# Attention and mixture-of-experts block on one core: one mask product a half, one transposition of the maxima a unit, and gate logits in four column strips

## The chip, the cores and the metric

The kernel runs on one core of one Trainium2 chip. The metric is the device time of one execution in microseconds (us), the median of the runs. Engines are called as in the profile: PE is TensorE's matmul stream, PEld its weight loads, DVE is VectorE, ACT is ScalarE, POOL is GpSimd, and SP issues most of the DMAs.

## The reference

The input x has 8 batches of 512 tokens of width 256. The program computes

```
x = x + attention(layernorm(x))      # 16 heads of width 16, causal, softmax over the keys
x = x + ffn(layernorm(x))            # 16 experts, top 2, plus a shared expert
```

For the attention, Q, K and V are products with 256x256 weights, the logits are Q K^T / 4 with later keys set to minus infinity, and the heads' results go through W_O. The ffn takes gate logits of each token for 16 experts, one more logit for the weight of the shared expert (17 in all), chooses the two best experts of each token, and adds the shared expert's output times a sigmoid.

## The kernel before, in words

The program has two parts. The attention part handles the batches in turns; the second part (from about 440 us on) ranks the tokens by expert, gathers them, and runs the experts. The change touches only the attention part.

Softmax needs the greatest logit of each query before the exponential. So each batch does the product of Q and K twice. In the first pass (step "max") PE makes logits with queries on the partitions, adds the causal mask by further small products into the same PSUM bank, and DVE reduces each row to its negated maximum in `neg_max` (L685). Step "mT" transposes these maxima into rows (L825), ACT copies them to `max_row` (L588), and two DMAs on SP's queue (L345) put them into a spare row of the Q stack. In the second pass (step "S", L806) the products K Q then come out with the maximum already subtracted, ACT takes the exponential (L604), POOL sets the masked part of the diagonal blocks to zero (L467), and step "PV" (L817) multiplies with V in four column strips of 32.

A batch has two units of eight heads. A unit's heads are stacked in two halves of 64 rows each (Q and K as parts of a split into high and low), so products of the two halves run side by side in PE. The first pass of a unit is eleven jobs (`MAX_JOBS`): eight with one head a half, two with two, one with four. Each job fills two PSUM banks, one a half. Its mask is made of four small bf16 products (L790): a half has only 64 rows, and the mask of 128 queries is written as 64 queries at a time, so each half gets a product over 128 key columns and one over 64, times the heads of the job.

Step "L" makes the gate logits of a batch that is one turn older: for each 128 tokens and each 128 of the width, the transposed tokens `x2T` are the stationary operand and the 17 gate columns the moving one (L893), eight products in each of two steps; DVE copies them out (L713).

What runs when is written out by hand in the list `TURN`; every engine goes through the same list in order and takes its own part of each step. A step of the list takes the next PSUM bank of eight in turn and waits until the step that had it eight places earlier was emptied (by DVE for "max", by ACT's exponential for "S"). The other waits that matter here: step "Q" waits until DVE has made `x_lower` (L647) after ACT's copy `xT_hi` (L560); step "O" waits for `oT_lo` (L647); "PV" waits for POOL's masks of its group; the first "S" of a unit waits for the maxima's DMAs. On SP's queue the maxima's DMAs are queued between the writes and reads of the Q and K stacks of the next batch.

At the start, POOL writes the constants (`ident`, `ident_rows`, `mask_rows`), PE waits for 13 of these steps, and SP loads the gate weights after the other weights.

Of the kernel before, what the change touches and what calls it, by code (L numbers as in the profile page):

```python
# [5 lines left out]
P = 128  # L6
B, S, D = 8, 512, 256
# [4 lines left out]
HU = 8  # L12
# [7 lines left out]
NEG = -1.0e30  # L20
# [30 lines left out]
for g in range(GROUPS):  # L51
# [24 lines left out]
def steps_of_turn(it):  # L76

    steps = []
    for kind, offset, *rest in TURN:
# [6 lines left out]
        else:  # L86
# [5 lines left out]
              "O": "dve", "x2T": "act", "L": "dve"}  # L92
# [100 lines left out]
def build_attention(nc, ctx, ident, stacks, projected, w_lo, x_lower, rows_held, heads_held, x, wq, wk, wv, wo, gates, shared_up, shared_down, logits_all, top, index,  # L193
# [15 lines left out]
    gates_sb = sb("gates_sb", [P, DK, LOGITS], f32)  # L209
    ident_rows = sb("ident_rows", [P, HALVES, P], bf16)  # L210
# [27 lines left out]
    neg_max = [sb(f"neg_max{u}", [P, TB, HU], f32) for u in range(UNITS)]  # L238
    max_rows_of = sb("max_rows_of", [QUADRANT * (UNITS - 1) + HU, S], f32r)
    max_row = [max_rows_of[u * QUADRANT:u * QUADRANT + HU] for u in range(UNITS)]  # L240
# [15 lines left out]
    weights_in, gates_in = [sem(f"weights_in{n}") for n in range(4)], sem("gates_in")  # L256
    w_hi_made, w_lo_made = sem("w_hi_made"), sem("w_lo_made")
# [54 lines left out]
    def _(sp):  # L312
# [102 lines left out]
        sp.dma_start(gates_sb[:, :, :], gates).then_inc(gates_in, 16)  # L415
# [17 lines left out]
    def _(pool):  # L433
# [56 lines left out]
        chain.step(pool.memset(ident_rows[:, :, :], 0.0))  # L490
        chain.step(pool.memset(mask_rows[:, 0, :], 0.0))
        chain.step(pool.memset(mask_rows[:, 1, :], NEG))
# [8 lines left out]
        select(ident_rows[:, 0, :], ALU.not_equal, 1.0, 0, -1, 1)  # L501
        select(ident_rows[:, 1, :], ALU.not_equal, 1.0, ROWS, -1, 1)
        select(mask_rows[:, 0, :], ALU.is_ge, NEG, 0, -1, 1)
        select(mask_rows[:, 1, :], ALU.is_gt, 0.0, ROWS, 1, -1)
        chain.wait()
        select(ident_rows[:, 1, :], ALU.not_equal, 1.0, -ROWS, -1, 1)
        select(mask_rows[:, 1, :], ALU.is_ge, 0.0, -ROWS, 0, 1)
# [1197 lines left out]
```

## Time and profile before

| | |
|---|---|
| median of 3 runs | 773.57 us (771.24 to 773.67) |
| span of the profiled execution | 768.6 us |
| PE busy | 698.2 us, 91% |
| DVE busy | 523.6 us, 68% |
| ACT busy | 400.9 us, 52% |
| POOL busy | 330.9 us, 43% |
| attention part, about | 0 to 440 us |
| one turn in the middle | 47.0 us |

The span is measured from the first to the last instruction of the profiled execution; a run's time holds some microseconds more around it. Busy times of PE are unions of matmuls whose ends are modelled, so a high share alone doesn't say that PE is the limit.

### The profile page before, as it was taken

To read this page: it belongs to the slowest core of one execution; us is meant where nothing else is said; L and a number is where in the kernel's file an instruction comes from. 1 tells how busy PE (TensorE), PEld (TensorE's weight loads), DVE (VectorE), ACT (ScalarE), POOL (GpSimd) and SP (SyncE) were. 2 spreads that over 40 slices of the span, in tenths; PEclk is the share of its full clock that TensorE was granted. 3 is DMA by queue.
4 is the path that set the end of the run, shared out by engine and by line. 5 is a ranking of instruction groups with operands and counts; after the bars stand their busy time and mean duration, and the time that the engine had idled before them with its cause. 6 is when DMAs were issued, how large, how long until landed. Compare 5 with 4: busy or idle time off the path is not lost. (4 is left out here: it accounts for less than half of the span.)

```text
span 768.6 us, 16584 instructions
## 1 busy us (share of the span) xinstructions
PE 698.2 (91%) x5906; PEld 555.8 (72%) x5906; DVE 523.6 (68%) x1158; ACT 400.9 (52%) x779; POOL 330.9 (43%) x678
## 2 busy tenths in 40 slices
PE   3589999999999999999999687999899999899992
PEld 3456576676767667676656586888699999798882
DVE  4387788887888888787853678456655555438874
ACT  3126667566675757757666415334556666512330
POOL 5205445273552725525283327777300000067774
PEclk9789999999999999999999979999899999999997
DMA  4958577576875758847433297656446556378764
GB/s 131 320 202 305 195 273 244 208 247 243 302 262 188 257 205 302 276 169 241 153 112 108 85 387 239 213 188 209 158 139 190 187 186 193 112 231 266 255 222 134
DMA packets 100398, 164.02 MB, mean 213 GB/s; under 512 B 7648, under 2 KB 74208, under 8 KB 96096
## 3 DMA queue, kind: packets, MB, share of 16 engines
q1 hardware_dynamic: 94176, 146.18, 56.3%
q0 software_dynamic: 6144, 16.79, 6.6%
q8 instruction: 50, 0.82, 0.4%
q14 instruction: 28, 0.23, 0.1%
HBM read 86.66 MB, written 76.02 MB: 212 GB/s over the span
## 5 line engine op out<-in xcount | busy, mean ns | idle before, releaser
L685 DVE TENSOR_REDUCE neg_max<-ps_w 128x1 f32<-128x512 f32 (+3 forms) x352 | 202.7, 633 | 43.7 <-PE ps_w L790 43.5
L604 ACT ACTIVATE probs<-ps_w 128x512 f32<-128x512 f32 x320 | 165.3, 617 | 10.1 <-PE ps_w L806 10.0
L435 POOL TENSOR_TENSOR pool_scratch<-minus_half 1x1 f32<-1x1 f32 x190 | 34.8, 183 | 232.2 <-ACT probs L604 199.4
L1202 POOL DMA_INDIRECT ex<-yg_dram,slots x64 | 64.9, 1014 | 150.2 <-DMA yg_dram<-y 131.0
L467 POOL TENSOR_SCALAR_AFFINE_SELECT probs<-probs 128x256 f32<-128x256 f32 (+1 forms) x224 | 93.8, 430 | 0.0
L1190 POOL DMA_INDIRECT xg_dram<-srow,slots x64 | 70.7, 1104 | 32.7 <-issue 19.2
L1233 ACT ACTIVATE rows_held<-ps_f 128x512 f32<-128x512 f32 (+1 forms) x42 | 25.0, 596 | 110.4 <-PE ps_f L190 110.4
L817 PE MATMUL ps_w<-probs,v_aug 128*32 128x512 f32 (+3 forms) x1024 | 77.2, 443 | 0.3 <-DVE logits_all L713 0.3
L188 PE MATMUL ps_f<-stacks 128*128 128x512 f32 x154 | 61.6, 400 | 4.1 <-DVE rows_held L1433 4.1
L817 PEld LDWEIGHTS ps_w<-probs,v_aug 128*32 128x32 f32 x1024 | 31.2, 111 | 41.1 <-issue 32.7
L190 PE MATMUL ps_f<-stacks 128*128 128x512 f32 x154 | 60.5, 393 | 0.0
L189 PE MATMUL ps_f<-x_lower,stacks 128*128 128x512 f32 x154 | 60.4, 392 | 0.0
L188 PE MATMUL ps_f<-stacks,heads_held 128*128 128x256 f32 (+1 forms) x192 | 57.3, 298 | 0.9 <-ACT y L1269 0.9
L612 ACT ACTIVATE o_raw<-ps_w 128x512 f32<-128x512 f32 x32 | 19.4, 605 | 74.0 <-PE ps_w L817 74.0
L189 PE MATMUL ps_f<-w_lo,heads_held 128*128 128x256 f32 (+1 forms) x192 | 55.9, 291 | 0.0
L190 PE MATMUL ps_f<-stacks,heads_held 128*128 128x256 f32 (+1 forms) x192 | 55.7, 290 | 0.0
L1433 DVE TENSOR_TENSOR rows_held<-ps_f,rows_held 128x512 f32<-128x512 f32 (+1 forms) x42 | 29.0, 691 | 38.6 <-ACT rows_held L1233 38.3
L790 PE MATMUL ps_w<-mask_rows,ident_rows 64*128 64x128 bf16 (+2 forms) x704 | 53.2, 229 | 0.0
L188 PE MATMUL ps_f<-ex,stacks 128*128 x160 | 49.6, 310 | 2.4 <-DVE x_lower L1471 2.4
L782 PE MATMUL ps_w<-stacks 64*128 64x256 f32 (+3 forms) x256 | 41.3, 376 | 9.5 <-DMA stacks<-qk_dram 9.1
L189 PE MATMUL ps_f<-ex,stacks 128*128 x160 | 46.1, 288 | 0.0
L190 PE MATMUL ps_f<-ex,x_lower 128*128 x160 | 46.0, 287 | 0.0
(187 smaller groups left out, 1768.0 us busy)
## 6 DMA issues: line engine op xcount, KB each, us to landing
qk_dram<-projected SPq DMA_DIRECT2D x96, 256.0 KB, 6.2
stacks<-qk_dram SPq DMA_DIRECT2D x16, 1024.0 KB, 7.4
heads_held<-qk_dram SPq DMA_DIRECT2D x12, 1024.0 KB, 6.4
xg_dram<-zeros SPq DMA_DIRECT2D x20, 512.0 KB, 10.6
srow<-xg_dram SPq DMA_DIRECT2D x40, 256.0 KB, 2.9
ex<-experts SPq DMA_DIRECT2D x4, 1536.0 KB, 14.8
yg_dram<-projected SPq DMA_DIRECT2D x20, 256.0 KB, 2.2
yg_dram<-y SPq DMA_DIRECT2D x20, 256.0 KB, 2.2
```

What stands on the lines that cost most here:

```text
L188: pe.matmul(out, s_hi, m_hi, start=start, stop=False)
L189: pe.matmul(out, s_hi, m_lo, start=False, stop=False)
L190: return pe.matmul(out, s_lo, m_hi, start=False, stop=stop)
L435: ticks = Ticks(pool, pool_ticks, lambda: pool.tensor_tensor(out=pool_scratch[:, 0:1], in0=minus_half[0:1, 0:1], in1=minus_half[0:1, 0:1], ...
L467: masked = pool.affine_select(out=diagonal, in_=diagonal, compare_op=ALU.is_ge, fill=0.0, base=0, pattern=[[0, number], [1, P]], channel_m ...
L604: act.activation(probs[:, g, p * PAIR + half * BANK:p * PAIR + (half + 1) * BANK], ps_w[:, plan.bank(kind, which, half), :], ACT.Exp).then ...
L685: dve.tensor_reduce(out=neg_max[u][:, qt, first:first + len(heads)], in_=bank[:, 0:len(heads) * width].rearrange("p (h n) -> p h n", h=len ...
L782: pe.matmul(outs[half][:, i * width:(i + 1) * width], q_st[u][b % 2][rows, slot, qt * P:(qt + 1) * P], k_st[u][b % 2][rows, slot, 0:width] ...
L790: made = pe.matmul(blocks, ident_rows[rows, part, :], mask_rows[rows, part, first:P].unsqueeze(1).to_broadcast([ROWS, len(heads), P - first]),
L817: made = pe.matmul(out[hh * STRIP:(hh + 1) * STRIP, kt * P:S], v_aug[b % 2][:, kt, group * GH + hh, :], probs[:, g, pair * PAIR + col:pair ...
L1190: pool.indirect_dma_start(out=xg_rows, out_offset=bass.IndirectOffsetOnAxis(ap=slots[:, c, n:n + 1], axis=0), in_=srow[:, b % 2, t, :], in ...
L1202: pool.indirect_dma_start(out=back[:, m, c, :], out_offset=None, in_=yg_rows, in_offset=bass.IndirectOffsetOnAxis(ap=slots[:, c, m:m + 1], ...
```

## The change

Three parts of the attention part change.

First, the mask. One row of the 64 of a half now masks a pair of queries, 2r and 2r+1. The row's keys after 2r+1 hold -2^126 and key 2r+1 holds -2^50; the stationary side has 1 for query 2r and 2^-76 for query 2r+1. For the odd query the products are then -2^50 and -2^-26. So one product of 128 key columns for each half covers all 128 queries, and a job has two mask products instead of four.

Second, the maxima. `neg_max` is laid out by head and then block of queries, so all 32 columns of a unit are transposed at once into 32 partitions of 128 columns. ACT copies 32x128 instead of 8x512, and each of the two DMAs has 16 pieces of 512 bytes instead of 4 of 2 KB.

Third, the logits. The gates, padded with zeros to 32 columns, are the stationary operand. Step "G" makes eight products of 128 token columns, four at a time in four column strips; ACT copies the bank to `logits_T`; step "L", which follows later in the list, transposes it back in one product, and DVE copies the 17 columns of four blocks at once. "G" stands one job later than the first "L" stood, just ahead of a "PV", and "L" stands where the second one stood.

At the start POOL has 9 select steps in four rounds instead of 8 in three, and one memset fewer; DVE clears `gates_sb` first, and SP waits for that ahead of the gates' load.

```diff
-    ("S", 0, 0, 1, 4), ("moments_x", 2), ("max", 1, 0, 0), ("mT", 0, 1), ("oT", 0, 0), ("W", 7, 2), ("L", -1, 0), ("W", 7, 3),
-    ("max", 1, 0, 1), ("PV", 0, 1), ("max", 1, 0, 2), ("S", 0, 1, 0, 0), ("S", 0, 1, 0, 1), ("L", -1, 1), ("U", 8, 6), ("max", 1, 0, 3),
+    ("S", 0, 0, 1, 4), ("moments_x", 2), ("max", 1, 0, 0), ("mT", 0, 1), ("oT", 0, 0), ("W", 7, 2), ("W", 7, 3),
+    ("max", 1, 0, 1), ("G", -1, 0), ("PV", 0, 1), ("max", 1, 0, 2), ("S", 0, 1, 0, 0), ("S", 0, 1, 0, 1), ("L", -1, 0), ("U", 8, 6), ("max", 1, 0, 3),
...
-                             max_row[u][half * SLOTS_U:(half + 1) * SLOTS_U, :].bitcast(f32)).then_inc(max_row_in[u], 16)
+                             max_row[u][half * SLOTS_U * TB:(half + 1) * SLOTS_U * TB, :].bitcast(f32)).then_inc(max_row_in[u], 16)
...
+        sp.wait_ge(gates_cleared, 1)
+        sp.dma_start(gates_sb[:, :, 0:LOGITS], gates).then_inc(gates_in, 16)
...
-                act.activation(max_row[u][:, :], bank[0:HU, :], ACT.Copy).then_inc(freed["act"], 1)
+                act.activation(max_row[u][:, :], bank[0:HU * TB, 0:P], ACT.Copy).then_inc(freed["act"], 1)
...
+            elif kind == "G":
+                if which[0]:
+                    act.wait_ge(freed["dve"], plan.freed("L", (which[0] - 1, 0))[1])
+                act.activation(logits_T[:, :], bank[:, 0:P], ACT.Copy).then_inc(freed["act"], 1)
...
-                dve.tensor_copy(logits_all[:, b * TB + 2 * n:b * TB + 2 * n + 2, :],
-                                bank[:, 0:2 * LOGITS].rearrange("p (t e) -> p t e", t=2)).then_inc(freed["dve"], 1)
+                b = which[0]
+                dve.tensor_copy(logits_all[:, b * TB:(b + 1) * TB, :],
+                                bank[:, 0:P].rearrange("p (t e) -> p t e", t=TB)[:, :, 0:LOGITS]).then_inc(freed["dve"], 1)
...
-            for queries in range(HALVES):
-                first = queries * ROWS
-                for half, out in enumerate(outs):
-                    rows, part = slice(half * ROWS, (half + 1) * ROWS), queries ^ half
-                    blocks = out[:, 0:len(heads) * width].rearrange("p (h n) -> p h n", h=len(heads))[:, :, width - P + first:width]
-                    made = pe.matmul(blocks, ident_rows[rows, part, :],
-                                     mask_rows[rows, part, first:P].unsqueeze(1).to_broadcast([ROWS, len(heads), P - first]),
-                                     start=False, stop=queries == HALVES - 1)
+            for half, out in enumerate(outs):
+                rows = slice(half * ROWS, (half + 1) * ROWS)
+                blocks = out[:, 0:len(heads) * width].rearrange("p (h n) -> p h n", h=len(heads))[:, :, width - P:width]
+                pe.matmul(blocks, query_rows[rows, :], mask_rows[rows, half, :].unsqueeze(1).to_broadcast([ROWS, len(heads), P]),
+                          start=False, stop=True).then_inc(work_ready, 1)
...
-            for t in range(TB):
-                made = pe.transpose(out[0:HU, t * P:(t + 1) * P], neg_max[u][:, t, :], ident[:, :])
-            made.then_inc(work_ready, 1)
+            pe.transpose(out[0:HU * TB, 0:P], neg_max[u][:, :, :].rearrange("p h t -> p (h t)"), ident[:, :]).then_inc(work_ready, 1)
...
+            elif kind == "G":
+                pe.wait_ge(freed["act"], plan.freed("x2T", (which[0], 1))[1])
                 out = bank_for(kind, which)
-                for t in (2 * which[1], 2 * which[1] + 1):
-                    for k in range(DK):
-                        made = pe.matmul(out[:, (t % 2) * LOGITS:(t % 2 + 1) * LOGITS], x2T[:, k, t * P:(t + 1) * P], gates_sb[:, k, :],
+                for k in range(DK):
+                    for t in range(TB):
+                        made = pe.matmul(out[t * STRIP:(t + 1) * STRIP, 0:P], gates_sb[:, k, :], x2T[:, k, t * P:(t + 1) * P],
                                          start=k == 0, stop=k == DK - 1)
                 made.then_inc(work_ready, 1)
+            elif kind == "L":
+                pe.wait_ge(freed["act"], plan.freed("G", which)[1])
+                out = bank_for(kind, which)
+                pe.transpose(out[:, 0:P], logits_T[:, :], ident[:, :]).then_inc(work_ready, 1)
```

## Rows read from the trace of the kernel before

**Rows 1.** Busy times of the whole span, from the page.

```profile
PE 698.2 (91%) x5906; PEld 555.8 (72%) x5906; DVE 523.6 (68%) x1158; ACT 400.9 (52%) x779; POOL 330.9 (43%) x678
```

**Rows 2.** Busy time by stretch: stretch, length, busy of each engine, PEclk, DMA.

```profile
96.40:143.40 47.00, 46.25 (x482) 32.35 (x480) 38.50 (x95) 30.31 (x59) 22.50 (x66) 1.00 0.72 248
...
374.00:396.00 22.00, 19.52 (x185) 13.43 (x183) 16.79 (x38) 14.04 (x28) 12.99 (x32) 0.92 0.17 52
```

**Rows 3.** Groups of instructions by line: count, busy us, mean ns, idle before.

```profile
L685 DVE TENSOR_REDUCE neg_max<-ps_w 128x1 f32<-128x512 f32 (+3 forms) x352 | 202.7, 633 | 43.7 <-PE ps_w L790 43.5
...
L790 PE MATMUL ps_w<-mask_rows,ident_rows 64*128 64x128 bf16 (+2 forms) x704 | 53.2, 229 | 0.0
...
L893 PE MATMUL ps_w<-gates_sb,x2T 128*128 128x17 f32 x128 | 16.1, 259 | 0.0
...
L825 PE MATMUL ps_w<-ident,neg_max 128*8 128x128 f32 x64 | 9.6, 272 | 3.5 <-DVE neg_max L685 3.4
...
L588 ACT ACTIVATE max_rows_of<-ps_w 8x512 fp32r<-8x512 f32 x16 | 9.4, 587 | 9.3 <-PE ps_w L825 9.1
```

**Rows 4.** Weight loads in order of time: start, length, instructions merged.

```profile
157.65 0.12 PEld L790 LDWEIGHTS ps_w<-mask_rows,ident_rows 64*128 64x128 bf16 x4 [0.15 <-issue]
157.72 0.19 PEld L806 LDWEIGHTS ps_w<-stacks 64*128 64x128 f32 x2
```

**Rows 5.** Matmuls in order of time, from three places of one turn.

```profile
195.88 0.39 PE L188 MATMUL ps_w<-w_hi,oT_hi 128*128 128x256 f32 x1
...
211.89 0.60 PE L825 MATMUL ps_w<-ident,neg_max 128*8 128x128 f32 x4
212.33 0.60 PE L873 MATMUL ps_w<-ident,o_raw 128*128 128x128 f32 x4
212.76 0.96 PE L893 MATMUL ps_w<-gates_sb,x2T 128*128 128x17 f32 x8
213.66 0.50 PE L782 MATMUL ps_w<-stacks 64*128 64x512 f32 x2
...
214.19 2.36 PE L817 MATMUL ps_w<-probs,v_aug 128*32 128x512 f32 x32
...
216.86 0.71 PE L806 MATMUL ps_w<-heads_held,k_st 64*128 64x512 f32 x4
217.50 1.06 PE L893 MATMUL ps_w<-gates_sb,x2T 128*128 128x17 f32 x8
...
222.39 0.50 PE L188 MATMUL ps_w<-xT_hi,w_hi 128*128 128x512 f32 x1 [0.67 <-DVE x_lower L647]
```

**Rows 6.** DVE in order of time, in the same turn.

```profile
186.12 4.61 DVE L685 TENSOR_REDUCE neg_max<-ps_w 128x1 f32<-128x384 f32 x8 [1.43 <-PE ps_w L790]
...
194.42 1.28 DVE L647 SCALAR_TENSOR_TENSOR oT_lo<-ps_w,oT_hi 128x512 fp32r<-128x512 f32 x2
```

**Rows 7.** ACT in order of time, in the same turn.

```profile
216.62 0.60 ACT L612 ACTIVATE o_raw<-ps_w 128x512 f32<-128x512 f32 x1 [3.15 <-PE ps_w L817]
217.44 3.04 ACT L604 ACTIVATE probs<-ps_w 128x512 f32<-128x512 f32 x6 [0.22 <-PE ps_w L806]
220.41 1.09 ACT L560 ACTIVATE xT_hi<-ps_w 128x512 fp32r<-128x512 f32 x2
```

**Rows 8.** POOL in order of time, at the start and in the same turn.

```profile
6.82 0.18 POOL L435 TENSOR_TENSOR pool_scratch<-minus_half 1x1 f32<-1x1 f32 x1 [2.59 <-DVE mean_var L642]
...
213.08 0.62 POOL L467 TENSOR_SCALAR_AFFINE_SELECT probs<-probs 128x512 f32<-128x512 f32 x1
```

**Rows 9.** SP's issue of the maxima's two DMAs in the same turn.

```profile
213.49 1.30 SPq L345 DMA_DIRECT2D heads_held<-max_rows_of  x2
```

**Rows 10.** DMA issues of the page: KB each, median us to landing.

```profile
yg_dram<-projected SPq DMA_DIRECT2D x20, 256.0 KB, 2.2
```

**Rows 11.** Busy time by stretch, columns as in rows 2, around a fall of the clock.

```profile
385.00:388.40 3.40, 2.00 (x23) 1.12 (x22) 3.36 (x12) 2.15 (x5) 2.53 (x7) 1.00 0.00 0
388.40:391.80 3.40, 3.40 (x29) 1.56 (x24) 2.04 (x5) 0.00 (x0) 3.40 (x6) 0.51 0.00 0
```

More of the change, by code:

```diff
@@ L19 @@
 EPS = 1e-5
-NEG = -1.0e30
+MASK_LATER = -2.0 ** 126
+MASK_NEXT = -2.0 ** 50
+ODD_QUERY = MASK_NEXT / MASK_LATER
 SCALE = float(DH) ** -0.5
@@ L91 @@
 EMPTIED_BY = {"xT": "dve", "fT": "dve", "Q": "dve", "K": "dve", "max": "dve", "mT": "act", "V": "act", "oT": "dve", "oTT": "dve",
-              "O": "dve", "x2T": "act", "L": "dve"}
+              "O": "dve", "x2T": "act", "G": "act", "L": "dve"}
 SPLIT_STEPS = ("xT", "fT", "Q", "K", "oTT")
@@ L208, in build_attention @@
     w_hi = sb("w_hi", [P, 4, DK, D], f32r)
-    gates_sb = sb("gates_sb", [P, DK, LOGITS], f32)
-    ident_rows = sb("ident_rows", [P, HALVES, P], bf16)
+    gates_sb = sb("gates_sb", [P, DK, STRIP], f32)
+    logits_T = sb("logits_T", [P, P], f32)
+    query_rows = sb("query_rows", [P, P], bf16)
     mask_rows = sb("mask_rows", [P, HALVES, P], bf16)
@@ L237, in build_attention @@
     const_rows = probs[0:P // PARTS, 1, 0:2 * SLOTS_U * S].rearrange("p (op n) -> p op n", op=2)
-    neg_max = [sb(f"neg_max{u}", [P, TB, HU], f32) for u in range(UNITS)]
-    max_rows_of = sb("max_rows_of", [QUADRANT * (UNITS - 1) + HU, S], f32r)
-    max_row = [max_rows_of[u * QUADRANT:u * QUADRANT + HU] for u in range(UNITS)]
+    neg_max = [sb(f"neg_max{u}", [P, HU, TB], f32) for u in range(UNITS)]
+    max_rows_of = sb("max_rows_of", [UNITS * HU * TB, P], f32r)
+    max_row = [max_rows_of[u * HU * TB:(u + 1) * HU * TB] for u in range(UNITS)]
     o_raw = sb("o_raw", [P, 2, S], f32)
@@ L256, in build_attention @@
     weights_in, gates_in = [sem(f"weights_in{n}") for n in range(4)], sem("gates_in")
+    gates_cleared = sem("gates_cleared")
     w_hi_made, w_lo_made = sem("w_hi_made"), sem("w_lo_made")
@@ L489, in _ @@
         chain.step(pool.memset(ident[:, :], 0.0))
-        chain.step(pool.memset(ident_rows[:, :, :], 0.0))
-        chain.step(pool.memset(mask_rows[:, 0, :], 0.0))
-        chain.step(pool.memset(mask_rows[:, 1, :], NEG))
+        chain.step(pool.memset(query_rows[:, :], 0.0))
+        chain.step(pool.memset(mask_rows[:, :, :], MASK_LATER))
         chain.wait()
@@ L500, in _ @@
         select(ident[:, :], ALU.not_equal, 1.0, 0, -1, 1)
[L501 to L504, printed above, removed]
+        for half in range(HALVES):
+            select(mask_rows[:, half, :], ALU.is_gt, 0.0, half * P, 1, -2)
+        select(query_rows[:, :], ALU.not_equal, 1.0, 0, -1, 2)
         chain.wait()
-        select(ident_rows[:, 1, :], ALU.not_equal, 1.0, -ROWS, -1, 1)
-        select(mask_rows[:, 1, :], ALU.is_ge, 0.0, -ROWS, 0, 1)
+        for half in range(HALVES):
+            select(mask_rows[:, half, :], ALU.not_equal, MASK_NEXT, half * P - 1, 1, -2)
+        select(query_rows[:, :], ALU.not_equal, ODD_QUERY, 1, -1, 2)
         chain.wait()
-        select(mask_rows[:, 1, :], ALU.is_ge, NEG, ROWS, -1, 1)
+        select(query_rows[:, :], ALU.not_equal, 1.0, -P, -1, 2)
+        chain.wait()
+        select(query_rows[:, :], ALU.not_equal, ODD_QUERY, 1 - P, -1, 2)
         pool.wait_ge(moments_done[0], 1)
@@ L684, in step @@
                 width, first = (qt + 1) * P, half * SLOTS_U + heads[0]
-                dve.tensor_reduce(out=neg_max[u][:, qt, first:first + len(heads)],
+                dve.tensor_reduce(out=neg_max[u][:, first:first + len(heads), qt],
                                   in_=bank[:, 0:len(heads) * width].rearrange("p (h n) -> p h n", h=len(heads)),
@@ L711, in step @@
             elif kind == "L":
-                b, n = which
-                dve.tensor_copy(logits_all[:, b * TB + 2 * n:b * TB + 2 * n + 2, :],
-                                bank[:, 0:2 * LOGITS].rearrange("p (t e) -> p t e", t=2)).then_inc(freed["dve"], 1)
+                b = which[0]
+                dve.tensor_copy(logits_all[:, b * TB:(b + 1) * TB, :],
+                                bank[:, 0:P].rearrange("p (t e) -> p t e", t=TB)[:, :, 0:LOGITS]).then_inc(freed["dve"], 1)
             elif kind == "R":
-                dve.wait_ge(freed["dve"], plan.freed("L", (which, 1))[1])
+                dve.wait_ge(freed["dve"], plan.freed("L", (which, 0))[1])
                 for t in range(which * TB, (which + 1) * TB):
@@ L728, in split_weights @@
                                       in1=weight_view(w_hi[:, n, k], n, u).bitcast(f32), op=ALU.subtract).then_inc(w_lo_made, 1)
+        dve.memset(gates_sb[:, :, :], 0.0).then_inc(gates_cleared, 1)
         step("moments_x", 0)
```

6 lines of the change are left out of this document (removed).

## The prediction

> **What bounds the kernel now.** I read the page's busy shares first [rows 1]: PE leads with 91% of the span, DVE has 68%. A share over the whole span is an average, so the next view is the busy time by stretch [rows 2]. In a turn of the middle (47.0 us) PE is busy 46.25 us, DVE 38.50, ACT 30.31, and the clock is at its upper level, 2.4 GHz. Five turns in a row look like this one. So what PE no longer does is a gain as long as nobody else stands in the way, and DVE with 8.5 us left is the next in line. The groups by line [rows 3] size what the change touches: the mask products are busy 53.2 us, the logits 16.1 us, the transpositions of the maxima 9.6 us. Then I read the order of time in one turn, engine by engine [rows 4 to 9], for one question: at which places does PE already start the moment another engine lets it?
>
> **What PE saves, in a turn.** Mask: in a job of one head, the weights of the four mask products begin to load at 157.65 and those of the next product at 157.72 [rows 4]. The next weights can go in only when the second pair has started, so the second pair costs 0.07 us. Its columns grow with the heads: I take 0.12 us for two heads and 0.15 for four. A unit has 8 x 0.07 + 2 x 0.12 + 0.15 = 0.95 us, a turn 1.9. The upper bound is 0.07 a head, 16 x 0.07 x 2 = 2.2; the lower one is half of that, 1.1, if most of the second pair lies beside a load.
>
> Maxima: four transpositions go from 211.89 to 212.33, 0.11 each [rows 5]. Three of four go, in two units: 0.66. The wider weights (32 columns for 8) lie beside other work, since L873 with 128 columns in the same rows has the same 0.6 us for four.
>
> Logits: the first eight products take 212.76 to 213.66, 0.90; the second eight have a length of 1.06 against 0.96, so 1.0 [rows 5]. 1.90 go. What comes: eight products of 128 columns in four strips. L817 streams 2 x (512 + 384 + 256 + 128) columns in four strips in at most 2.36 us, 0.9 ns a column, so 256 columns are 0.24 us; I take 0.3. If the strips don't run side by side, it is eight times 0.11, 0.9 us. "L" is one transposition, 0.11, with its entry 0.15. Net 1.45, lower bound 0.85.
>
> PE thus saves 1.9 + 0.66 + 1.45 = 4.0 us of 47.0 in a turn.
>
> A rule speaks against the strips. The Trainium skill (TensorEngine Tiling (Array Packing), Tiling Modes, Key Properties) says that a change of tiling mode drains TensorE. By it a step with a mode of its own would pay twice; from the last mask products to L817 and back I would put some 0.2 us each by these rows, 0.4 in a turn, and the saving would be 3.6. But "G" stands directly ahead of "PV", which has the same 128x32 strips, so no mode is added; the trace of before shows that neighbour but not "G" itself.
>
> **What of it arrives.** I cut the turn where PE waits for somebody.
>
> Stretch A, from DVE's start at 186.12 to the start of "O" at 195.88. DVE works without a pause worth naming from 186.12 to 195.70, where `oT_lo` ends (194.42 + 1.28) [rows 6], and "O" begins 0.18 us later [rows 5]. DVE's work isn't changed. Gain: 0. PE's saving there (six jobs and an "mT", about 0.9 us) becomes waiting.
>
> Stretch B, "O" to the job ahead of the next "PV": PE sets the pace. Three jobs with two, one and one head: 0.12 + 0.07 + 0.07 = 0.25. Two more jobs ahead of "PV" gain nothing, since "PV" needs the bank that DVE empties for the first of them.
>
> Stretch C, that "PV" to "Q" at 222.39. Here PE would save most: 1.3 us ahead of the second "PV" (at 214.19) and 1.1 behind it. But the second "PV" needs POOL's mask, done at 213.08 + 0.62 = 213.70 [rows 8], and that follows exponentials which ACT runs without pause after the first "PV". So "PV" comes 0.45 earlier, not 1.3. One job behind it gives 0.07. From 217.44 ACT is busy without pause to 221.50 (3.04, then the two copies `xT_hi`) [rows 7], DVE makes `x_lower` from them, and "Q" starts at its end with 0.67 us of idle PE before [rows 5]. So the saving of the second "L", 0.85 us, is lost behind ACT. Gain: 0.5.
>
> Stretch D, "Q" to the next A: PE sets the pace, four jobs of one head, 0.27.
>
> A turn gains 0.25 + 0.5 + 0.27 = 1.0 us; the five middle ones 5.1. The first turn has no logits of an older batch, but PE waits less for ACT there, and part of it runs at half the clock, where a product saved counts double: 1.4, and 0.2 ahead of it. The turn from 331.6 to 374 has no "Q" and "K": 0.7. From 374 to 396 PE is busy 19.52 of 22.00 and waits for DVE and ACT [rows 2]: 0.1. In the tail the maxima reach "S" 0.3 us earlier; the last logits end while DVE still works on the shared expert, so their saving is covered: 0.3 in all. Sum: 5.1 + 1.4 + 0.2 + 0.7 + 0.1 + 0.3 = 7.8 us.
>
> **Edits that I cost at nothing.** ACT's copy of the maxima falls from 0.587 us [rows 3] to something under it, and ACT's new copy for "G" lies in its idle 3.15 us ahead of 216.62 [rows 7]; uncovered it would be at most 0.59 us a turn. "L" waits for this copy; behind it in PE's queue would be a job and the exponentials' products, but a "PV" of 2.3 us lies between "G" and "L". Only in the last turn do the two stand next to each other, and there DVE is the later one. DVE saves a copy of 0.19 us a turn in a stretch where ACT binds. POOL's additional round at the start (some 0.6 us) lies in its idle 2.59 us [rows 8]; DVE's memset lies before its first data. Uncovered, the two are under 1 us once.
>
> The maxima's DMAs: issued at 213.49 in 1.30 us, and "S" starts at 216.86 [rows 5, 9]. They now have more and smaller pieces. The nearest row is a 256 KB write that lands in 2.2 us [rows 10]: by it the second lands at 214.1 + 2.2 = 216.3, from which 0.3 for the shorter copy come off; the new start of "S" is 216.3. Cost 0, at the other end 0.5 us in a turn.
>
> **Rivals.**
> 1. Everything arrives: 4.0 us in each of some 7.3 turns, 29 us, 744. For it: PE busy 46.25 of 47.0. Against it: the three waits of A and C, which already end 0.2 us, 0.5 us and nothing ahead of PE. Half arrives: 759.
> 2. The other side, the clock. PE's savings become pauses: ahead of "Q" 0.67 + about 1.0 us within a few microseconds. From 385.0 to 388.4 PE was busy 2.00 of 3.40, and the clock then fell from 2.4 to 1.2 GHz for 3.4 us, in which PE was busy throughout [rows 11]. One such fall costs up to 1.7 us. Once in each of seven turns it costs 11.9 against 7.8 gained: +4.1, 777.7. It decides from five falls on. Against it: PE would have about 1.7 us of pauses where 1.4 brought the fall, but spread over 5 us. The Trainium skill (TensorE: Matmul & The Clock Gate, Part 1) says that the clock is put down when PE is too little busy; the trace agrees at 388.4, and by that rule this rival's 777.7 would stand.
> 3. The maxima land late: by 1.5 us instead of 0.5 or less, C loses its gain and 0.5 more: about 1.0 x 7, which leaves 772.8, no change.
> 4. The pauses are filled otherwise or other costs eat the gain (strips one after another, drains): no difference, 772.5.
>
> **The numbers.** The profiled execution has a span of 768.6 us; minus 7.8 it is 760.8. The median of the runs is 773.57, 5.0 us above that span, so 765.8. About 0.3% (2.3 us) is what a measurement here can tell from no change. Chances: forecast 0.50, with its own range 761 to 770 (up to three falls of the clock, or a stretch that gives twice as much); half or all of PE's saving 0.18; clock 0.14; late maxima 0.08; nothing left 0.10. From these: faster by over 0.3% 0.70 (forecast and rival 1, plus a little), the same 0.17, slower 0.13. The range to 8 in 10 leaves out the full saving below and the worst of the clock above: 756 to 776.
>
> **What would show it.** PE's busy time in a middle turn falls by about 4 us while the turn shortens by about 1 to 46.0; the idle time ahead of "Q" grows from 0.67 to about 1.6 us; PE waits for `oT_lo` about 0.9 us ahead of "O"; "PV" waits for POOL's mask; DVE's idle time on L685 falls from 43.5 us to some 36. L790 has 352 matmuls, the logits 64 and 8 instead of 128. The prediction is wrong if the turn is shorter than 45 us (then the waits I call binding moved with PE), if the clock row shows falls in the middle turns, or if "S" waits for the maxima's DMA.

## The result, and the profile after

The changed kernel takes 768.8 us (median of 20 runs, 763.63 to 771.08), the kernel before 771.25 (20 runs on the same chip, 769.15 to 774.76; its first three, shown earlier, had a median of 773.57). The ratio with its 95% interval is 0.9958 [0.9944, 0.9973]. By it the change is faster by 0.42% or 3.2 us (the two medians alone lie 2.45 us apart), where 7.8 us were forecast; the time forecast was 765.8 us. The profiled execution has a span of 768.3 us, against 768.6 before, and its run took 770.05, among the longest of the 20.

The first line of the page after, which answers to [rows 1], and the busy time of one middle turn, which answers to the first of [rows 2]:

```profile
PE 683.4 (89%) x5513; PEld 535.9 (70%) x5514; DVE 522.2 (68%) x1151; ACT 397.4 (52%) x787; POOL 331.1 (43%) x678
```

```profile
142.70:188.80 46.10, 44.03 (x431) 29.95 (x431) 38.31 (x94) 29.84 (x60) 22.55 (x66) 1.00 0.73 252
```

PE is busy 14.8 us less in all, and 2.2 us less in a middle turn, which is 46.1 us long. The groups by line, which answer to [rows 3] (count, range in ns as min/median/max in the second fence):

```profile
L695 DVE TENSOR_REDUCE neg_max<-ps_w 128x1 f32<-128x512 f32 (+3 forms) x352 | 202.5, 632 | 42.0 <-PE ps_w L799 41.0
L823 PE MATMUL ps_w<-probs,v_aug 128*32 128x512 f32 (+3 forms) x1024 | 80.2, 456 | 2.1 <-POOL probs L472 2.1
L799 PE MATMUL ps_w<-mask_rows,query_rows 64*128 64x128 bf16 (+2 forms) x352 | 46.1, 256 | 0.0
```

```profile
L896 PE MATMUL ps_w<-x2T,gates_sb x128: 272/273/298, 118.8 to 434.8; 128*32 128x128 f32 x128
L902 PE MATMUL ps_w<-ident,logits_T x8: 327/328/329, 122.9 to 435.9; 128*128 128x128 f32 x8
L830 PE MATMUL ps_w<-ident,neg_max x16: 269/269/273, 53.4 to 392.5; 128*32 128x128 f32 x16
```

The counts of the mask and of "L" are as promised; the records split each of the 64 products of "G" in two. DVE's idle time ahead of its reductions fell by 1.7 us only, not by 7.5: the forecast of that row was wrong. "PV" (L823) now waits for POOL's mask 2.1 us in all; before, its idle time was 0.3 us, none of it for POOL. Matmuls in order of time at the places of [rows 5], one turn:

```profile
190.77 1.09 PE L764 MATMUL ps_w<-ident,o_tok 128*128 128x128 f32 x8 [0.46 <-DVE o_tok L704]
...
194.17 0.36 PE L190 MATMUL ps_w<-w_hi,oT_hi 128*128 128x256 f32 x1
...
209.73 0.27 PE L830 MATMUL ps_w<-ident,neg_max 128*32 128x128 f32 x1
209.86 0.63 PE L877 MATMUL ps_w<-ident,o_raw 128*128 128x128 f32 x4
...
210.92 0.64 PE L896 MATMUL ps_w<-x2T,gates_sb 128*32 128x128 f32 x16
211.79 2.36 PE L823 MATMUL ps_w<-probs,v_aug 128*32 128x512 f32 x32 [0.23 <-POOL probs L472]
...
215.07 0.33 PE L902 MATMUL ps_w<-ident,logits_T 128*128 128x128 f32 x1
215.34 0.44 PE L793 MATMUL ps_w<-stacks 64*128 64x384 f32 x2
...
219.90 0.50 PE L190 MATMUL ps_w<-xT_hi,w_hi 128*128 128x512 f32 x1 [1.28 <-DVE x_lower L657]
```

From one start to the next: "mT" 0.13 (before 211.89 to 212.33, 0.44), "L" 0.27; "G" is busy 0.64 with a pause behind it. Three pauses of PE are new or longer: 0.46 ahead of the transpositions of `o_tok`, 0.23 ahead of the second "PV", and 1.28, where it was 0.67, ahead of "Q". Ahead of "O" there is none. DVE and ACT in the same turn, which answer to [rows 6] and [rows 7]:

```profile
184.46 4.61 DVE L695 TENSOR_REDUCE neg_max<-ps_w 128x1 f32<-128x384 f32 x8 [1.30 <-PE ps_w L799]
...
192.75 1.28 DVE L657 SCALAR_TENSOR_TENSOR oT_lo<-ps_w,oT_hi 128x512 fp32r<-128x512 f32 x2
...
218.56 1.29 DVE L657 SCALAR_TENSOR_TENSOR x_lower<-ps_w,xT_hi 128x512 fp32r<-128x512 f32 x2 [0.84 <-ACT xT_hi L566]
```

```profile
214.21 0.60 ACT L622 ACTIVATE o_raw<-ps_w 128x512 f32<-128x512 f32 x1 [2.31 <-PE ps_w L823]
214.99 3.04 ACT L614 ACTIVATE probs<-ps_w 128x512 f32<-128x512 f32 x6 [0.18 <-PE ps_w L812]
217.87 1.14 ACT L566 ACTIVATE xT_hi<-ps_w 128x512 fp32r<-128x512 f32 x2
```

Now the whole execution. ACT copies the maxima of a batch's first unit (L594, before L588) once a turn. Four of these copies after the change, batches 2 to 5:

```profile
142.69 0.27 ACT L594 ACTIVATE max_rows_of<-ps_w 32x128 fp32r<-32x128 f32 x1
...
188.80 0.27 ACT L594 ACTIVATE max_rows_of<-ps_w 32x128 fp32r<-32x128 f32 x1
...
234.85 0.27 ACT L594 ACTIVATE max_rows_of<-ps_w 32x128 fp32r<-32x128 f32 x1
...
282.13 0.27 ACT L594 ACTIVATE max_rows_of<-ps_w 32x128 fp32r<-32x128 f32 x1
```

From each to the next it is 46.11, 46.05 and 47.28 us. All of them, and what follows the last one up to DVE's last search for an expert's `index`, the end of the attention part:

```
            first copy   six turns                                  to batch 7   its copy to   behind
                                                                                 last index    it
before      53.1         43.88 47.03 47.02 47.07 47.11 47.03        42.15        64.8          329.4
after       53.7         42.90 46.06 46.11 46.05 47.28 46.05        42.62        67.4          330.1
```

The five middle turns give 3.7 us, the first one 1.0. From batch 6's copy (332.3 before, 328.2 after) to the last `index`, which is called the tail from here on, the changed kernel loses: 42.62 + 67.4 = 110.0 against 107.0. Busy times there (stretch, length, busy of each engine, PEclk, DMA), as in [rows 11]:

```profile
357.70:361.10 3.40, 2.34 (x22) 1.44 (x18) 3.08 (x6) 3.40 (x9) 2.92 (x10) 1.00 0.92 284
361.10:364.50 3.40, 3.25 (x21) 1.32 (x22) 2.44 (x15) 3.20 (x7) 2.45 (x9) 0.50 0.87 325
...
398.70:402.10 3.40, 2.45 (x18) 1.35 (x16) 0.68 (x2) 3.40 (x8) 2.42 (x10) 1.00 0.57 199
402.10:405.50 3.40, 2.73 (x17) 1.45 (x20) 0.54 (x1) 3.40 (x8) 2.19 (x7) 0.50 0.88 260
405.50:408.90 3.40, 3.40 (x29) 1.16 (x22) 1.75 (x14) 2.91 (x7) 2.24 (x8) 0.50 0.74 269
```

Between 330 and 435 us the clock stood at 1.2 GHz once before, for 3.4 us from 388.4 on. After, it does so for 3.4 from 361.1, 3.4 from 385.0 and 6.8 from 402.1. What the last of them costs can be read from the last two groups of "PV", before and after:

```profile
407.26 2.36 PE L817 MATMUL ps_w<-probs,v_aug 128*32 128x512 f32 x32
...
412.62 2.36 PE L817 MATMUL ps_w<-probs,v_aug 128*32 128x512 f32 x32
```

```profile
404.30 4.49 PE L823 MATMUL ps_w<-probs,v_aug 128*32 128x512 f32 x32
...
411.75 2.36 PE L823 MATMUL ps_w<-probs,v_aug 128*32 128x512 f32 x32
```

The first of the two begins 3.0 us earlier than before and ends only 0.8 earlier, and from it to the second it is 7.45 us, where it was 5.36.

### The profile page after: what moved, and what is told of

Its sections match the earlier page's. It is cut to its first block and busy times, and to the rows that moved or that the text cites. A ratio compares the mean times of both kernels' runs of the same rounds, so it can differ in the third digit from the quotient of the medians.

```text
span 768.3 us, 15816 instructions
## 1 busy us (share of the span) xinstructions
PE 683.4 (89%) x5513; PEld 535.9 (70%) x5514; DVE 522.2 (68%) x1151; ACT 397.4 (52%) x787; POOL 331.1 (43%) x678
## 5 line engine op out<-in xcount | busy, mean ns | idle before, releaser
L823 PE MATMUL ps_w<-probs,v_aug 128*32 128x512 f32 (+3 forms) x1024 | 80.2, 456 | 2.1 <-POOL probs L472 2.1
L823 PEld LDWEIGHTS ps_w<-probs,v_aug 128*32 128x32 f32 x1024 | 33.9, 113 | 44.7 <-issue 37.1
L799 PE MATMUL ps_w<-mask_rows,query_rows 64*128 64x128 bf16 (+2 forms) x352 | 46.1, 256 | 0.0
```

Source lines behind the costliest of these rows:

```text
L799: pe.matmul(blocks, query_rows[rows, :], mask_rows[rows, half, :].unsqueeze(1).to_broadcast([ROWS, len(heads), P]), start=False, stop=True ...
L823: made = pe.matmul(out[hh * STRIP:(hh + 1) * STRIP, kt * P:S], v_aug[b % 2][:, kt, group * GH + hh, :], probs[:, g, pair * PAIR + col:pair ...
```

## The experiments

Three questions: which part gives what, which waits bind, and what the clock costs. Each ratio is against runs of the kernel before that were taken beside it: a median of 772.38 us (29 runs) for `mask_alone`, `maxima_alone`, `logits_alone` and `changed_again`, 770.71 (29 runs) for `dve_light`, `V_early`, `fill_tail` and `fill_both`, and 772.24 (20 runs) for the other four. Turn lengths are those of the middle turns of the profiled execution.

### One part alone

`mask_alone` has the mask's edit and nothing else of the change.

```diff
+            for half, out in enumerate(outs):
+                rows = slice(half * ROWS, (half + 1) * ROWS)
...
+                pe.matmul(blocks, query_rows[rows, :], mask_rows[rows, half, :].unsqueeze(1).to_broadcast([ROWS, len(heads), P]),
+                          start=False, stop=True).then_inc(work_ready, 1)
```

> Only the mask products of the change, from the kernel before. Waits theory (what PE saves becomes waiting in the stretches where DVE, POOL's mask or ACT let PE start): the middle turn falls by 0.26 (stretch B) + 0.41 + 0.07 (C, up to the limit of 0.45 that POOL's mask sets) + 0.28 (D) = 1.0 us from 47.03, as much as the whole change gave (46.06). Additive theory (PE sets the pace, the parts add up): 2.0 us, so 45.0, and the other two parts should then give what is left of the whole, nothing. Clock theory: the time of the whole run follows the granted clock, about 1.2 us for each fall of 3.4 us at the lower level, so at a mean clock of 0.966 it is 5 us faster than before and at 0.957 only 1 us.

Measured: 766.97 us, ratio 0.9928 [0.9901, 0.9955]; turn 46.26, 0.77 less than before. That is neither the 1.0 of the waits theory nor the 2.0 of the additive one; of the two the first is the nearer.

`maxima_alone` has the new layout, the one transposition and the new pieces of the DMAs.

```diff
+            pe.transpose(out[0:HU * TB, 0:P], neg_max[u][:, :, :].rearrange("p h t -> p (h t)"), ident[:, :]).then_inc(work_ready, 1)
```

> Only the one transposition of the maxima with its copy and DMAs, from the kernel before. Waits theory: of 2 x 0.33 us only the one ahead of the second PV counts, a middle turn of 47.03 - 0.33 = 46.7; if POOL's mask has less room than 0.45 us, less. Additive theory: 0.66 us, 46.4. Late maxima: some middle turn in which S waits for the DMA, 0.6 us longer, as one of five turns of the changed kernel showed. Over the run 1.5 to 2.5 us faster, if the clock is the same.

Measured: 769.87 us, 0.9972 [0.9955, 0.999]; turn 46.71, 0.32 less, as the waits theory said, but one turn of 48.58.

`logits_alone` has "G" and the new "L".

```diff
-    ("S", 0, 0, 1, 4), ("moments_x", 2), ("max", 1, 0, 0), ("mT", 0, 1), ("oT", 0, 0), ("W", 7, 2), ("L", -1, 0), ("W", 7, 3),
-    ("max", 1, 0, 1), ("PV", 0, 1), ("max", 1, 0, 2), ("S", 0, 1, 0, 0), ("S", 0, 1, 0, 1), ("L", -1, 1), ("U", 8, 6), ("max", 1, 0, 3),
+    ("S", 0, 0, 1, 4), ("moments_x", 2), ("max", 1, 0, 0), ("mT", 0, 1), ("oT", 0, 0), ("W", 7, 2), ("W", 7, 3),
+    ("max", 1, 0, 1), ("G", -1, 0), ("PV", 0, 1), ("max", 1, 0, 2), ("S", 0, 1, 0, 0), ("S", 0, 1, 0, 1), ("L", -1, 0), ("U", 8, 6), ("max", 1, 0, 3),
```

> Only the logits in column strips (steps G and L), from the kernel before. Waits theory: the 0.9 us of the first L less 0.5 for G count ahead of the second PV, 0.4 us of the turn (46.65); the 0.65 us of the second L are lost behind ACT's exponentials and show as idle PE ahead of Q, 1.3 us instead of 0.67. Additive theory: 1.0 us, 46.0. Drain theory (the strips cost a change of tiling mode each time): G takes over 0.9 us and the turn doesn't fall.

Measured: 770.79 us, 0.9971 [0.995, 0.9991]; turn 46.63, 0.40 less, as the waits theory said. The drain theory is out: "G" takes 0.64 us, not over 0.9.

`changed_again` is the changed kernel once more, on the chip of these three.

> The changed kernel once more, on the same chip as the three parts. Waits theory: middle turns of 46.06 us again, the sum of the three parts (1.0 + 0.33 + 0.4 = 1.7) is more than the whole (0.97). Additive theory: the whole is the sum. Clock theory: time and mean granted clock go together again, 763.6 us at 0.967 to 771.1 at 0.957 in the runs so far.

Measured: 768.3 us, 0.9952 [0.9927, 0.9978]; turn 46.05, 0.98 less. The parts sum to 0.77 + 0.32 + 0.40 = 1.49 in a turn and the whole gives 0.98: about a third of what the parts do alone is lost when they are together. The mask alone is as fast as the three together; the intervals overlap.

`mask_maxima` leaves the logits as before.

```diff
-            elif kind == "G":
-                pe.wait_ge(freed["act"], plan.freed("x2T", (which[0], 1))[1])
+            elif kind == "L":
+                if which[1] == 0:
+                    pe.wait_ge(freed["act"], plan.freed("x2T", (which[0], 1))[1])
```

> The mask and the maxima as in the changed kernel, the logits as before (two steps L of eight products each, placed as before). Waits theory: mask alone took a middle turn from 47.03 to 46.26, maxima alone to 46.71, logits alone to 46.63, and the three together to 46.05. PE keeps its 1.3 us of logits products in the stretch that the wait for x_lower ends, so without the logits' part nothing is lost there: the turn is 46.0 to 46.2 and the pause ahead of Q is 0.6 to 0.9 us instead of 1.28, the clock falls less in the tail, and the time is that of the changed kernel or up to 2 us less (766.5 to 768.5). Rival: the logits' part carries its own 0.3 to 0.4 us a turn beside the other two: the turn is 46.3 to 46.4 and the time 1 to 3 us above the changed kernel's.

Measured: 769.12 us, 0.9952 [0.9927, 0.9977]; turn 46.06, one of 48.67. The turn is that of the waits theory: beside the other two parts the logits add nothing to a middle turn. The time is 0.6 us over its forecast, with the long turn. The start of "Q" in the traces of `mask_maxima`, `maxima_alone` and `logits_alone`:

```profile
219.82 0.50 PE L190 MATMUL ps_w<-xT_hi,w_hi 128*128 128x512 f32 x1 [0.74 <-DVE x_lower L650]
```

```profile
222.93 0.50 PE L188 MATMUL ps_w<-xT_hi,w_hi 128*128 128x512 f32 x1 [0.67 <-DVE x_lower L647]
```

```profile
222.05 0.50 PE L188 MATMUL ps_w<-xT_hi,w_hi 128*128 128x512 f32 x1 [1.24 <-DVE x_lower L654]
```

With the new logits the pause is 1.24 (`logits_alone`) and 1.28 (the changed kernel), without them 0.67 to 0.74: PE's saving behind the second "PV" turns up as this pause, 0.55 us of it.

### Which waits bind

`dve_light` lets the reductions of five of a turn's 22 jobs read half of their keys, so that these maxima are those of half a row.

```diff
+                seen = width // 2 if (u, n) in ((0, 9), (0, 10), (1, 0), (1, 1), (1, 2)) else width
```

> The changed kernel with DVE reducing only the first half of the key columns in five jobs of stretch A (jobs 9 and 10 of the first unit, 0 to 2 of the second); the maxima then miss part of the keys. DVE has about 9 x 0.25 = 2.2 us less to do there. Waits theory: stretch A is set by DVE up to PE's own work, so the turn falls by about the 0.7 to 0.9 us of PE's saving that was lost there, to 45.2; PE's pause ahead of the transpositions of o_tok (0.46 us) goes. Additive theory (PE sets the pace in A): no change, 46.06.

Measured: 763.46 us, 0.989 [0.9863, 0.9917]; turn 45.57, which is 0.48 less than the changed kernel's, where 0.7 to 0.9 were expected. DVE in its trace, in the stretch ahead of "O":

```profile
183.88 3.00 DVE L696 TENSOR_REDUCE neg_max<-ps_w 128x1 f32<-128x384 f32 x8 [1.30 <-PE ps_w L800]
188.11 0.26 DVE L702 RECIPROCAL inverse<-ps_w 128x16 f32<-128x16 f32 x1 [1.22 <-PE ps_w L878]
```

From 183.88 to "O" at 193.11 it is 9.23 us, against 9.71: all of the 0.48 comes from here, so DVE bound this stretch. Its eight reductions end 1.6 us earlier, and then DVE waits 1.22 us for PE's transpositions. PE was that close behind, which is why the gain is less than forecast.

`V_early` puts the first "V" of a turn ahead of "O" in the list.

```diff
-    ("mT", 0, 0), ("oT", -1, 3), ("U", 8, 1), ("max", 0, 1, 1), ("max", 0, 1, 2), ("oTT", -1, 0), ("oTT", -1, 1), ("U", 8, 2), ("K", 1, 1),
+    ("mT", 0, 0), ("oT", -1, 3), ("U", 8, 1), ("max", 0, 1, 1), ("max", 0, 1, 2), ("V", 1, 0), ("oTT", -1, 0), ("oTT", -1, 1), ("U", 8, 2), ("K", 1, 1),
```

> The changed kernel with the first V step moved in the hand-written order from after O into stretch A, ahead of the transpositions of o_tok, where PE pauses 0.46 us. Waits theory: the pause is filled, O starts later by about 0.9 us but 1.4 us of PE's work are gone behind it: the turn falls by 0.4 to 0.6, to 45.5. Rival: the transpositions of o_tok and with them DVE's oT_lo come later by as much as V takes, and the turn gains nothing or loses up to 0.4.

Measured: 768.61 us, 0.996 [0.9939, 0.9982]; turn 46.08. No gain, so the rival holds: DVE's first sum behind "O" comes 8.0 us after the maxima's copy, where it was 7.1, so the product that was moved only pushes "O" back by its own length. PE has no microsecond to spare there, although DVE binds: its transpositions feed the same chain.

`xT_early` moves ACT's copies `xT_hi` ahead of two of its exponentials.

```diff
-    ("W", 8, 5), ("S", 0, 1, 0, 2), ("oT", 0, 1), ("xT", 2, 0), ("xT", 2, 1), ("S", 0, 1, 0, 3),
+    ("W", 8, 5), ("xT", 2, 0), ("xT", 2, 1), ("S", 0, 1, 0, 2), ("oT", 0, 1), ("S", 0, 1, 0, 3),
```

> The changed kernel with the two steps xT moved in the list ahead of S(0,1,0,2), so that ACT makes xT_hi before two of the exponentials and not after them. In the changed kernel's trace PE pauses 1.28 us ahead of Q for x_lower, which waits for xT_hi on ACT, behind the exponentials. Waits theory: this wait, not work on PE, sets the end of the last stretch of a turn; with the copies earlier the pause ahead of Q falls from 1.28 to 0.5 us or less, a middle turn goes from 46.05 to 45.3 to 45.7, and the time is 2 to 5 us below the changed kernel's 768.5 (764 to 766). Rival: ACT's exponentials only move behind Q and the next step S waits for its bank as long: the turn stays at 46.0 to 46.1 and the time at 768 to 769.

Measured: 764.75 us, 0.9894 [0.987, 0.9917]; turn 45.14. ACT and then PE in its trace:

```profile
215.80 2.07 ACT L614 ACTIVATE probs<-ps_w 128x512 f32<-128x512 f32 x4 [0.18 <-PE ps_w L812]
217.73 1.12 ACT L566 ACTIVATE xT_hi<-ps_w 128x512 fp32r<-128x512 f32 x2
218.69 2.12 ACT L614 ACTIVATE probs<-ps_w 128x512 f32<-128x512 f32 x4
```

```profile
219.26 0.47 PE L793 MATMUL ps_w<-stacks 64*128 64x256 f32 x4
...
219.82 0.47 PE L190 MATMUL ps_w<-xT_hi,w_hi 128*128 128x512 f32 x1
```

Four exponentials and then the copies, where it was six: "Q" begins without a pause, and a turn is 0.92 us shorter. Of everything tried this edit takes the most off a turn, and it adds no work to any engine.

`mask_xT` is the mask alone with the same move.

> The mask alone, maxima and logits as before, with the steps xT moved ahead of S(0,1,0,2) as in the run xT_early. The mask alone gave turns of 46.26 and 0.9928 of the time before. Waits theory: with xT_hi made earlier the stretch before Q is set by PE's own work again, which is longer here than in the changed kernel by the second L and the four transpositions (some 1 us): the turn is 45.8 to 46.2 and the time 1 to 3 us below the mask alone (764.5 to 766.5 beside a before of 771.5). Rival: the turn stays at 46.25 and the time at 0.993 of before.

Measured: 763.86 us, 0.9889 [0.9871, 0.9908]; turn 45.76, 0.50 less than with the mask alone. Against `xT_early`, measured beside it, it is no slower, although its turns are 0.6 longer: its slowest turn is 45.88 and that of `xT_early` 46.55, and `xT_early` had the lower clock (0.956 of full speed in the profiled execution, 0.968 in that of `mask_xT`).

### What the clock costs

`fill_tail` has 26 filler products (128 rows, 512 columns) where PE pauses in the last two turns; `fill_both` has 36 more ahead of the first maxima.

```diff
+        def filler(out, n):
+            for _ in range(n):
+                pe.matmul(out[:, 0:BANK], w_hi[:, 0, 0, 0:P], w_hi[:, 0].rearrange("p k d -> p (k d)"), start=True, stop=True)
```

> The changed kernel with needless products of 512 columns (0.22 us each) put into PE's pauses of the last two turns: one between the two banks of a job or of a pair of second-pass products where PE waits for ACT's exponentials, two ahead of the last second PV. The results are not changed by them. Clock theory: the falls at about 361, 385 and 402 us (3.4, 3.4 and 6.8 us long in the profile of the changed kernel) come from these pauses; with them filled the clock stays up and the run is 3 to 5 us faster than the changed kernel, the mean granted clock over 0.965. Rival (the falls cost nothing since ACT and DVE set the pace there, or added products are just more work): the same time or up to 2 us slower.

> As fill_tail, and 36 such products (8 us at the upper clock) in the 10 us in which PE waits for the first stack, ahead of the first job. Clock theory: the fall from 26.6 to 43.7 us goes, the first turn is PE-bound in part and gains 1 to 2 us more over fill_tail. Rival: DVE sets the pace of the first turn, no gain; if the products run at the lower clock they take 15 us and cost 5.

Measured: `fill_tail` 770.34 us, 0.9986 [0.9963, 1.0009]; `fill_both` 770.43, 0.9982 [0.9961, 1.0002]. The falls between 355 and 405 us are gone in both, and from batch 6's copy to the last index it took 111.1 us in `fill_tail`, longer than the 110.0 without fillers. The fillers at the start changed nothing that stands out: the first copy is at 53.3 us in `fill_both`, and at 52.2 to 55.9 in the other profiles with the change or a part of it. The fillers themselves stand in the way (from the trace of `fill_tail`):

```profile
355.05 0.50 PE L821 MATMUL ps_w<-stacks 64*128 64x512 f32 x2
355.48 0.50 PE L763 MATMUL ps_w<-w_hi 128*128 128x512 f32 x1
355.92 0.50 PE L821 MATMUL ps_w<-stacks 64*128 64x512 f32 x2
```

Here 0.43 us lie between starts. With these fillers the turn to batch 7 took 45.81 us, where `changed_again` had 41.21. So the two runs don't price the clock. `fill_mode` has 21 fillers (its expectation says 17; the list of steps gives 21) of the same 64 rows as the products around them.

```diff
+        def filler(out, b, u):
+            pe.matmul(out[:, 0:BANK], k_st[u][b % 2][0:ROWS, 0, 0:P], q_st[u][b % 2][0:ROWS, 0, 0:S], start=True, stop=True)
```

> The changed kernel with 17 filler products in the last two turns, of the same form as the products around them (64 rows, 512 columns, into the first bank of a step, where the step's own first product then overwrites it), placed between the waits for the two banks of a step, where PE pauses for the exponentials or for DVE. The results are unchanged. Theory of the clock in the tail: the falls at 361, 385 and 402 us come from these pauses and take back some 3 us of the gain that is there at 361; with the pauses filled they vanish at little cost, the intervals of the last two turns stay at or below 42.6 and 42, and the time is 2 to 4 us below the changed kernel's (764.5 to 766.5). Rival: PE is behind the exponentials there anyway and what the clock costs lies inside their wait; or the fillers themselves delay the next step: the falls go and the time stays within 1 us of the changed kernel's, or the falls stay.

Measured: 767.51 us, 0.9934 [0.9913, 0.9954]. Products and fillers, and the stretches that had the first fall, from its trace:

```profile
358.36 0.39 PE L785 MATMUL ps_w<-stacks 64*128 64x512 f32 x1
358.60 0.39 PE L821 MATMUL ps_w<-stacks 64*128 64x512 f32 x1
358.83 0.39 PE L785 MATMUL ps_w<-heads_held 64*128 64x512 f32 x1
```

```profile
357.70:361.10 3.40, 3.40 (x30) 2.19 (x28) 2.72 (x6) 3.40 (x8) 2.57 (x10) 1.00 0.95 308
361.10:364.50 3.40, 3.40 (x35) 2.19 (x39) 3.01 (x16) 3.40 (x8) 2.43 (x9) 1.00 0.98 370
```

Of the falls in the tail one is left (3.4 us from 394.6). Before, there was also one, but it fell elsewhere, and the place decides what a fall costs. The tail by its last four groups of "PV", from one start to the next (a star: the clock was at 1.2 GHz in this stretch; in `mask_alone` it was so twice ahead of the first group):

```
               turn to    its copy to    1st      2nd      3rd      4th to last    tail
               batch 7    1st group      to 2nd   to 3rd   to 4th   index
before         42.15      13.66          9.71*    9.46     5.36     26.55          107.0
mask_alone     41.53      16.52*         9.53     9.47     5.36     26.55          109.0
after          42.62*     14.11          9.62*    9.76*    7.45*    26.44          110.0
changed_again  41.21      14.13          9.54     11.33*   7.90*    26.42          110.5
fill_mode      41.41      14.29          9.62     11.13*   5.38     26.43          108.3
```

```profile
394.15 4.05 PE L832 MATMUL ps_w<-probs,v_aug 128*32 128x512 f32 x32 [2.42 <-POOL probs L472]
...
405.28 2.36 PE L832 MATMUL ps_w<-probs,v_aug 128*32 128x512 f32 x32
```

A fall at the first group costs next to nothing: that group then takes 4.05 us instead of 2.36, in the kernel before (from 388.09) as after it, but the second one starts as soon as without a fall (9.71 and 9.62 us later, against 9.54 and 9.62). The one in the turn to batch 7 costs 1.4 us (42.62 against 41.21 of the same kernel). The one of 3.4 us at the second group costs 1.7 in `fill_mode` (11.13 against 9.46), and the one of 6.8 us around the third 2.4 in the changed kernel (0.3 in the column before it and 2.1). The two of `changed_again` cost 4.4 together, the two of `mask_alone` 2.4. With these costs taken off, the tails are 106.1 to 106.6 us, 0.4 to 0.9 less than before, so the clock accounts for all that they lost, the 108.3 us of `fill_mode` too. The time of `fill_mode` missed its forecast of 764.5 to 766.5 us, and its interval overlaps those of the changed kernel (0.9934 against 0.9952 and 0.9958): for the median the price of the clock is an indication, not a proof.

## Why the prediction was right or wrong

The direction and the mechanism of a middle turn held: most of PE's saving becomes waiting, and a middle turn came out at 46.05 to 46.11, forecast 46.0. That the time, 768.8 us, lies inside my range of 761 to 770 is in part luck: I counted from the 773.57 of three runs, and twenty runs gave 771.25. From there the forecast is 763.5, and the gain was under half of what I said.

Stretch by stretch:

A, DVE's start to "O": 9.76 before, 184.46 to 194.17 = 9.71 after. Forecast 0, measured 0.05; `dve_light` shows that DVE binds it. But I named the wrong wait: PE doesn't wait for `oT_lo` ahead of "O" (0.9 us forecast, none measured) but for `o_tok`, 0.46 us ahead of its transpositions, and from there to "O" it works without a pause, 3.40 us after and 3.45 before.

B, "O" to the next "PV" (195.88 to 205.82 before, 194.17 to 203.87 after): 0.24, forecast 0.25.

C, that "PV" to "Q" (16.57 before, 16.03 after): 0.54, forecast 0.5. The second "PV" comes 0.45 us earlier within it, as forecast, and waits for POOL's mask; the rest is lost ahead of "Q", as `xT_early` shows by taking that wait away. I put that pause at about 1.6 us and it is 1.28.

D: about 0.14 is left of the 0.97, forecast 0.27, the one term of the middle turn that was too large. By the starts its four jobs save 0.03 (the one that "Q" follows) and three times 0.055, not 0.07 each.

PE's own saving: from a job's last product of Q and K to the next product, a job's mask gave 0.06, 0.11 and 0.22 us for one, two and four heads (I took 0.07, 0.12 and 0.15), and 0.03 for one head where products of 128 rows follow; the four transpositions gave 0.31 a unit (I took 0.33), "L" costs 0.27 (I took 0.15), "G" up to 0.64 (I took 0.3). The strips do run side by side, with an entry that I left out: the eight products of a "G" start within 0.37 us (210.92 to 211.29), one after another it would be 7 x 0.11 = 0.77. These two errors cost the turn nothing, since the steps stand in C, where other waits bind. That makes at most 3.5 us a turn, somewhat under the 4.0; but PE's busy time fell by 2.2 only, where I had promised about 4, and DVE's idle time on its reductions by 1.7 in all, not 7.5. The busy time counts to the modelled ends of products, which reach past the next start, so that many small pauses don't show: a poor measure of a saving, and I should have promised starts.

Where the other 4.6 us are. The profiled execution of the changed kernel gained only 0.3 us, 7.5 less than forecast: 0.8 less up to the first copy, 0.4 in the first turn, 1.4 in the middle ones, 4.1 in the tail, and 0.7 behind the last index, where nothing was changed. In `changed_again`, which gained 2.7, it is 0.7 more up to the first copy, then 0.1, 1.2 and 4.6 less, and 0.2 more. So the tail is the step that failed, in both. The forecast gave it a gain of 0.7 for the turn to batch 7, 0.1 and 0.3 behind it, 1.1 in all; measured is a loss of 3.0 and 3.5. I took the tail's terms from the work saved, with the clock unchanged, and argued rival 2 only for the place ahead of "Q" in the middle turns, where no fall came. As sizes of work the terms were not bad: where the clock stayed up the turn to batch 7 gained 0.9 (`changed_again`), and with the falls taken off the tail gains 0.4 to 0.9.

In the tail PE is already behind ACT's exponentials, and with its own work shorter the pauses between the products grow (0.38, 0.57 and 0.41 us ahead of 361.1). PE was busy 2.34 of the 3.40 us ahead of that fall; at the same place of the turn before the change it was 2.60, and no fall came. But `changed_again` was busy for as long there and kept the clock:

```profile
355.70:359.10 3.40, 2.34 (x22) 1.44 (x18) 3.07 (x6) 3.40 (x8) 2.92 (x10) 1.00 0.95 299
```

So the same pauses bring a fall in one execution and not in the next. What the runs show is this: with the pauses filled the falls go, and the change has more of them. Between 330 and 435 us its two profiles were at 1.2 GHz for 13.6 and 10.2 us, the one of the kernel before for 3.4. The medians fit: the mean granted clock is 0.966 over 29 runs of the kernel before and 0.961 over 20 runs of the changed one, and among the latter time and clock go together: 770.05 to 771.08 us at 0.957, 763.6 to 765.9 at 0.967 and 0.968. `fill_mode` is back at 0.966. Rival 2 is thus shown, at another place than I put it, with a price for a fall of 3.4 us from next to nothing to the 1.7 us that I gave as its most, by what PE does in it and what comes after.

The Trainium skill (TensorE: Matmul & The Clock Gate, A second HAM failure mode: psum-queue depth-cycling) says that small pauses between groups of products, often enough, make the clock fall too. The trace of the changed kernel agrees: the longest pause ahead of 361.1 is 0.57 us.

A second loss is in the middle: one turn of an execution is longer, 47.28 and 47.22 in the two profiles of the changed kernel, which takes 1.2 of the 5.1 us. Rival 3 has a part in it. The maxima's DMAs over the whole execution of the changed kernel and of `fill_mode`:

```profile
DMA to landing us min/median/max: 1.8/1.9/3.3
```

```profile
DMA to landing us min/median/max: 1.8/1.9/3.9
```

The usual landing is 1.9 us and costs nothing, as forecast. The latest one of the changed kernel belongs to the long turn: issued at 258.1 it landed 3.3 us later, and "S" started at 261.63 after a pause of 0.61. In all ten profiles with the new pieces one turn is 0.7 us or more longer than its neighbours (up to 2.6, where the clock fell as well); in the four without them (before, `mask_alone`, `logits_alone`, `mask_xT`) none is by more than 0.4. That the pieces cause it is argued from this; what holds up that one DMA is open, and the other 0.4 us of the long turn come from a reciprocal of DVE that starts late, at 236.40.

The start, forecast 0.2, gave no gain in one profile (first copy 0.6 later, at a low clock until 43.7 us instead of 40.3) and 0.9 in the other.

## What to carry to other kernels

Where several engines take turns at binding, the gain of an edit is that of the stretches where its engine sets the pace, and parts that gain alone don't add: the mask alone was as fast as all three. Then look at what the pauses say is late: here one wait, `xT_hi` behind two exponentials, was worth as much as the mask, for a move of two entries in a list. And an engine's saving that turns into pauses isn't free where PE already waits: read the granted clock in the stretches with the least busy PE before giving them a gain. A mean clock isn't enough either: the same fall cost next to nothing in one group of products and 1.7 us in the next.

The best version here is the mask with `xT_early`'s move, 0.9889 [0.9871, 0.9908], with the changed kernel and the same move beside it at 0.9894; these runs can't tell the two apart.

## What the runs showed of the hardware

Four column strips of 32 with 128 columns each, two rounds of four in f32, take 0.64 us at most, and their starts lie within 0.37 us.

One group of 32 products took 2.36 us at 2.4 GHz and 4.49 at 1.2 GHz.

A product of 128 rows between products of 64 rows: 0.43 us from start to start with 512 columns in `fill_tail`, against 0.23 to 0.24 for a filler of the neighbours' shape in `fill_mode` and 0.23 for the products of 128 rows among themselves in `fill_both`. So each change of shape costs about 0.2 us. In `fill_tail` each load of weights (0.19 us) starts with its own product, in `fill_mode` it runs beside the product before. The Trainium skill (TensorEngine Tiling (Array Packing), Tiling Modes, Key Properties) says that such a change drains TensorE; these two traces agree.
